# A second drain on GpSimd, between the last scatter of expert outputs and the sums of the final stage

## What was changed

A drain is put into POOL's program behind the last scatter, ahead of the first wait for loaded planes.

```diff
             send(NG - 1)
             for j in range(SCATTERED_FIRST, FTILES):
                 scatter(j)
+            gp.drain()
 
             for g in range(NG):
                 pool.wait_ge(S_ya[g], 32)
```

## The program it belongs to

```python
x = layernorm(x + attention(x))                    # top 8 of causal scores, plus local messages
xn = rms_norm(x, norm_scale)
scores_topk, idx = top_k(xn @ w_router.T, 2)
weights = softmax(scores_topk)
up = moe_linear(xf, ids, w_up)                     # row i goes through expert ids[i]
u, gate = split(up, 2)
down = moe_linear(u * silu(gate), ids, w_down)
out = sum(down.reshape(B, S, 2, D) * weights[..., None], axis=-2) + x
return layernorm(out)                              # fp32, 4 x 1024 x 128
```

## Where the time went without the edit

| | us |
|---|---|
| median of 3 runs | 338.68 |
| lowest and highest | 336.32, 339.68 |
| the profiled execution's own time | 338.29 |
| span of its profile | 336.5 |
| POOL busy in the span | 179.8 (53%) |
| TensorE (PE) busy | 270.3 (80%) |
| last scatter starts | 305.30 |
| first sum of the final stage starts | 311.12 |

### Its profile

How to read it: one execution, slowest core, us unless ns; L and a number is a source line. 1 busy time by engine, 2 the same in 40 slices (tenths; PEclk the granted TensorE clock), 3 DMA queues, 4 the chain that set the end, 5 groups by cost and what they waited for, 6 DMA issues and landing times.

```text
span 336.5 us, 7218 instructions
## 1 busy us (share of the span) xinstructions
PE 270.3 (80%) x1618; PEld 204.8 (61%) x1618; DVE 250.5 (74%) x1034; ACT 200.7 (60%) x531; POOL 179.8 (53%) x178
## 2 busy tenths in 40 slices
PE   4998968989997979797847989899999999980000
PEld 1554555668785747685735867688888888870000
DVE  0548659998786999999983768977777777760790
ACT  2657755567675668586645675455665656650491
POOL 0595880000035546246636646777777777773860
PEclk9999979999999899799975999999999999997555
DMA  7960000000001531001114551123445421113962
GB/s 208 348 183 0 2 1 1 2 0 2 1 18 50 199 117 41 24 19 49 34 33 118 128 128 44 51 83 90 125 117 136 108 83 41 51 50 89 370 213 79
DMA packets 26077, 28.87 MB, mean 86 GB/s; under 512 B 5029, under 2 KB 20647, under 8 KB 25652
## 3 DMA queue, kind: packets, MB, share of 16 engines
q1 hardware_dynamic: 20196, 17.28, 17.5%
q0 software_dynamic: 4848, 10.60, 9.7%
q10 hardware_dynamic: 992, 0.53, 0.6%
HBM read 17.27 MB, written 11.58 MB: 86 GB/s over the span
## 4 chain that ended last, share of the span: by engine, by line
PE 47%; DVE 17%; issue 13%; ACT 9%; DMA 8%; SPq 2%; POOL 1%; ACTq 0%; DVEq 0%; POOLq 0%
PE PS L554 8%; PE PS L534 6%; PE PS L461 5%; PE PS L536 4%; PE PS L535 4%; PE PS L543 4%; DMA xres<-in_mu 4%; PE PS L436 3%; ACT kT L816 3%; DVE pr L905 2%; PE PS L448 2%; PE PS L524 2%; DMA wup<-in_muT 2%; DVE ex L852 2%; PE PS L368 2%
## 5 line engine op out<-in xcount | busy, mean ns | idle before, releaser
L1358 POOL DMA_INDIRECT buckets<-rows,posi x64 | 64.0, 1000 | 92.6 <-DVE posi L1031 75.0
L1371 POOL DMA_INDIRECT expert_out<-sil,xg x39 | 38.3, 983 | 18.1 <-issue 9.3
L754 ACT ACTIVATE sg<-PS 128x256 f32<-128x256 f32 x71 | 27.3, 385 | 34.3 <-PE PS L536 34.3
L1137 DVE TENSOR_TENSOR hh<-PS,sg 128x256 f32<-128x256 f32 x71 | 30.1, 424 | 23.2 <-ACT sg L754 21.6
L554 PE MATMUL PS<-wdn,hT 128*128 x284 | 44.2, 278 | 0.7 <-DVE sil L1156 0.6
L461 PE MATMUL PS<-vp,pT 128*128 128x128 f32 x288 | 39.9, 286 | 4.1 <-DVE xres L917 3.4
L436 PE MATMUL PS<-kT,qT 128*128 128x512 f32 (+3 forms) x96 | 38.2, 509 | 2.7 <-ACT kT L645 2.7
L461 PEld LDWEIGHTS PS<-vp,pT 128*128 128x128 f32 x288 | 36.2, 199 | 5.9 <-issue 4.6
L554 PEld LDWEIGHTS PS<-wdn,hT 128*128 128x128 f32 x284 | 37.2, 191 | 1.7 <-issue 1.3
L1371 POOL DMA_INDIRECT expert_out<-pr,ex x32 | 31.5, 983 | 9.8 <-issue 7.0
L684 ACT ACTIVATE ex<-PS,nbias 128x128 f32<-128x128 f32 (+7 forms) x32 | 23.7, 740 | 20.7 <-DVE nbias L899 20.6
(11 more groups left out here) (181 smaller groups left out, 627.1 us busy)
## 6 DMA issues: line engine op xcount, KB each, us to landing
xg<-buckets SPq DMA_DIRECT2D x39, 65.5 KB, 2.4
ex<-buckets SPq DMA_DIRECT2D x32, 65.5 KB, 2.0
xres<-in_mu POOLq DMA_DIRECT2D x1, 2048.0 KB, 13.0
wup<-in_wupT SPq DMA_DIRECT2D x1, 2048.0 KB, 8.3
qT<-expert_out SPq DMA_DIRECT2D x8, 256.0 KB, 5.0
kT<-expert_out SPq DMA_DIRECT2D x8, 256.0 KB, 5.5
out<-kT SPq DMA_DIRECT2D x8, 256.0 KB, 2.3
wup<-in_muT SPq DMA_DIRECT2D x1, 1024.0 KB, 9.3
```

Of the source, the lines that this page charges most:

```text
L754: ac(sg[:, j % 2, :], PS[:, 1 + j % 2, HIDDEN:2 * HIDDEN], ACT.Silu).then_inc(S_si, 1)
L1137: tt(hh[:, j % 2, :], PS[:, 1 + j % 2, 0:HIDDEN], sg[:, j % 2, :], ALU.mult).then_inc(S_h, 1)
L1358: gp.indirect_dma_start(buckets, bass.IndirectOffsetOnAxis(ap=posi[:, g % SLOTS, k, t:t + 1], axis=0), rows[:, g % SLOTS, t, k, :], None). ...
L1371: gp.indirect_dma_start(ydram, bass.IndirectOffsetOnAxis(ap=row_of(j)[:, D:D + 1].bitcast(I32), axis=0), out_of(j), None, bounds_check=PAI ...
```

## On the chip

New time over old: 0.9904, so faster.

| | before | after |
|---|---|---|
| median, 20 runs each, us | 339.04 (336.32 to 340.89) | 335.9 (334.0 to 339.2) |
| ratio, 95% interval | | 0.9904 (0.9879 to 0.9929) |
| the profiled execution's own span, us | 336.5 | 335.8 |

The kernel got faster by 3.1 us by the medians, a little under 1%; by the interval of the ratio the gain lies between 2.4 and 4.1 us. The ratio leaves out one slow run after the change (339.2 us). The two spans differ by only 0.7 us, since in the profiled execution after the change the last scatter already ends 2.1 us later than in that of before (308.37 against 306.28 us), in work that comes ahead of the added drain.

What follows compares the result with a forecast made beforehand. POOL's closing drain was taken to bound the kernel: moving it saves the 4.8 us closing wait less 1.6 us of later stores, 3.2 us in all, giving 335.5 us, range 334.3 to 340.7.

Steps and rivals of the forecast that it cites:

- The last drain bounds the kernel: Block's end: POOL's closing drain runs about 7.8 us after its last work; SyncE waits 4.8 us with nothing else at work.
- The clearing up is paid once: POOL's drains: the 7.8 us clear up after issued DMAs; the new drain takes them over and the last gets short.
- Once for each DMA: POOL's drains: the 7.8 us clearing up is paid once for each DMA issued, so the new drain takes it over.
- The delay: Final stage: new drain ends about 314.1 us, second sum at 316.6 instead of 314.98 us, stores end 1.6 us later.
- The other side: Both drains: 7.8 us is a fixed price paid twice, 340.3 to 341.5 us; chance 0.16 for slower by over 1%.
- A drain paid twice: Added and last drain: each pays a fixed 7.8 us, the gain is gone, delay of 1.6 to 2.8 us reaches the end.
- A cheap first drain that leaves the last as it is: Added drain behind the last scatter: costs little and does not shorten the last drain; 338.7 us, no chance of its own given.

## Looking back

### Why the prediction was right, and which term it had too small

**The cause.** The kernel got faster because POOL's cost of draining moved from the kernel's end to a place where POOL was mostly idle. Before the change the kernel ended with POOL's drain. It cost 7.8 us behind POOL's last work, and for the last 4.8 us of it every other engine had finished and waited. The time of that drain goes with the DMAs that POOL has issued since its last drain, and not with the end of the kernel. Asked for right behind the last scatter, it costs the same 7.8 us there and the last one under 0.1 us, so the closing wait shrank from 4.8 to 0.2 us. The new drain is longer than the 4.84 us in which POOL had waited for loads, so the final stage's first sums came late and the stores ended 1.9 us later. 4.7 - 1.9 = 2.8 us is what the two profiles show for the stretch behind the last scatter; by the medians the gain is 3.1 us (339.04 to 335.9). The forecast was 3.2 us. That it comes so close to the medians is partly luck: the interval of the gain is 2.4 to 4.1 us, and the delay in the forecast was too small.

**The last drain bounds the kernel: right.** The prediction read this from a drain of 8.43 us beside a SyncE that had been waiting for 4.8 us. The cleanest test is a pair of kernels in which VectorE makes the first two sums, so that the drain delays nothing: adding the drain to that kernel took it from 338.71 to 334.45 us, with 24.7 and 24.8 us from the last scatter to SyncE's drain and 4.9 and 0.2 us from there to the end. With POOL doing additions instead of draining at the changed place the last drain kept its 7.8 us and the kernel wasn't faster than that of before (340.34 us against 339.69 us, ratio 1.0023, 0.9993 to 1.0053).

**The clearing up is paid once: right, and the most uncertain step.** The prediction took the 7.8 us for a clearing up after the DMAs issued, which the first drain behind them pays and the next doesn't. No row of before could tell it from a fixed price paid by each drain. The change itself did: the added drain cost 7.8 us and the last one under 0.1 us. That it is not simply the first drain that pays was shown by one placed behind only one of POOL's DMAs: it cost 0.1 us and left the last at 7.8 us, and the time hardly moved (338.36 us against 339.69 us, ratio 0.9967, 0.9938 to 0.9996). Nor does each drain that finds indirect DMAs pay a fixed 7.8 us: two drains behind 49 and 87 DMAs cost 4.0 and 7.2 us. The same sort of instruction thus costs 0.1, 7.8 or under 0.1 us in this kernel, by what was issued since the one before it.

**"Once for each DMA": the direction holds, a price for each DMA doesn't.** The forecast didn't need such a price, as the new drain stands behind the same DMAs as the last one did. With a second drain put in earlier, the costs were 2.5 us behind 25 DMAs, 4.0 behind 49, 7.2 behind 87 and 9.2 behind 111, about 0.083 us each from 49 on; but behind all 136 without a drain in between it was 7.8 us, not 11.3. A price in proportion doesn't hold over the whole range, nor does a ceiling of 7.8 us. No run separates the number of DMAs from their kind: all but one of the 136 are indirect.

**The delay: 1.6 us forecast, 1.9 us measured; this term was mis-sized.** The prediction put the new drain at 7.8 us from the end of the last scatter, POOL's first two sums right behind it, and let the delay of the stores be that of the second sum's end alone. In the trace POOL's first sum starts 7.93 us behind the last scatter (7.8 was taken), so the second sum ends about 1.7 us later than before; and behind it VectorE has two groups' statistics to make in a row, 0.88 + 0.78 us on the chain, where before the first group was done when the second came, so the second group's statistics start 0.3 us behind its sum and not at once. The difference of 0.3 us between forecast and measurement is no more than what the same stage varies by from one profiled execution to another (25.3 and 25.0 us), so its size rests on these steps of one trace. That each microsecond by which the first sum is late reaches the stores is plain from four kernels: the first sum starts 7.3, 7.3, 7.9 and 9.2 us behind the last scatter (additions in place of the drain, drains behind 49 and 87 DMAs, the change, drains behind 25 and 111), and from that scatter to SyncE's drain it takes 26.6, 26.6, 27.2 and 28.5 us.

That the loss sits in the first two sums was tested: with them on VectorE and the drain kept, the stretch from the last scatter to SyncE's drain is 24.8 us, against 24.7 us for the same kernel with no drain added and 27.2 us for the change; the kernel took 334.45 us against 339.02 us (ratio 0.985, 0.9805 to 0.9895).

**The other side didn't come.** A drain paid twice, the prediction's way to a slower kernel, would have shown 7.8 us in both places and 340 us or more; the last drain cost under 0.1 us. A cheap first drain that leaves the last as it is, the other rival, is what the drain behind one DMA was, and not the added one. More than one drain does cost more in sum, though, and what counts is the one on the final stage's path. Split at 49 DMAs, it shrank from 7.8 to 7.2 us and the stores ended 1.3 us later than before instead of 1.9 (335.19 us, ratio 0.989, 0.9835 to 0.9945, which can't be told from the change). Split at 25 DMAs, it grew to 9.2 us and the stores ended 3.2 us later than before.

The Trainium skill, VectorE: DVE Perf Modes, section "The DRAIN you can't avoid", tells of boilerplate drains of a constant ~12 ns on all five engines, from what runs ahead of and behind the kernel. Of the drains at this block's end only SyncE's is as short (7 ns); POOL's took 8,432 ns before the change and 650 ns after, of which under 0.1 us came behind its last work. So it is not a constant and not to be passed over as boilerplate.

The Trainium skill, Perfetto Trace Analysis, section "Per-instruction lifecycle: what the profiler-reported window actually captures", says that the record of such a sequencer instruction begins when its execution starts and ends when it completes. The new drain's record of 10,343 ns agrees in that its first 2.5 us run while POOL still works off its last two scatters; only the rest is counted here as its cost.

### What to carry to other kernels

Look at what ends last behind the final store: if one engine's closing drain keeps the others waiting, ask what it pays for. Where GpSimd has issued many DMAs, a drain of its own right behind the last one moves that cost into time in which GpSimd would wait anyway; it is free up to the length of that idle stretch, and what sticks out should not stand in front of the engine's next work on the chain (give the first pieces to the engine that waits for them). More drains cost more in sum (11.2 and 11.7 us in two against 7.8 us in one), so a further one is worth a try only if it shortens the one on the path: behind 49 of the DMAs it did (7.2 us), behind 25 it didn't (9.2 us). Neither kernel with two drains was shown to be faster than the one with the single added drain.

### What the runs showed of the hardware that was not expected

The cost of a POOL drain depends on the DMAs since the one before, but not in proportion: 0.1 us behind 1 DMA (a plain one of 2 MB), 2.5 us behind 25, 4.0 behind 49, 7.2 behind 87, 9.2 behind 111, and 7.8 behind 135 and 136. Bytes alone don't set it, since the one plain load of 2 MB cost 0.1 us; whether indirect DMAs cost more than plain ones wasn't tried. It isn't a wait for POOL's own data: at the end of the kernel before, POOL's last DMA had landed 2.1 us after its issue, some 20 us before the drain began, and the drain still took 7.8 us. Why 136 cost less than 111 wasn't settled.
